# First residual sum held in its PSUM bank while h is made; s_j spread at the seventh FFN block; h's two pairs turned apart, between feed tiles

**Trace summary.** How to read it: one execution, slowest core, us unless ns; L and a number is a source line. 1 busy time by engine, 2 the same in 40 slices (tenths; PEclk the granted TensorE clock), 3 DMA queues, 4 the chain that set the end, 5 groups by cost and what they waited for, 6 DMA issues and landing times.

```text
span 1708.2 us, 34859 instructions
## 1 busy us (share of the span) xinstructions
PE 1560.8 (91%) x10560; PEld 1407.6 (82%) x10560; DVE 1398.3 (82%) x3536; ACT 1218.4 (71%) x2100; POOL 1171.0 (69%) x1570
## 2 busy tenths in 40 slices
PE   3789999999999899999999999989999999999994
PEld 2688888888888888988888898879888888888883
DVE  4778887888888788878888888888888888888862
ACT  4667777877777677767776776767777776777753
POOL 2556776777676666666665665676878778777777
PEclk9899999999999999999999999999999999999997
DMA  6422224223321321121112112212121221212201
GB/s 206 130 93 81 87 76 136 88 75 105 114 79 50 114 85 50 51 99 51 51 65 85 50 51 99 75 50 75 63 99 63 75 75 63 99 63 80 83 26 50
DMA packets 72924, 137.13 MB, mean 80 GB/s; under 512 B 7200, under 2 KB 44960, under 8 KB 72736
## 3 DMA queue, kind: packets, MB, share of 16 engines
q1 hardware_dynamic: 72736, 134.90, 23.1%
HBM read 101.33 MB, written 33.55 MB: 79 GB/s over the span
## 4 chain that ended last, share of the span: by engine, by line
DVE 38%; PE 25%; issue 24%; POOL 6%; ACT 4%; DVEq 1%; DMA 1%; POOLq 0%; ACTq 0%; SPq 0%
PE ps_acc L791 9%; PE ps_hid L726 8%; DVE score L867 6%; DVE hid_lo L945 5%; PE ps_turn L740 5%; DVE h L924 5%; DVE h L929 4%; DVE dot_junk L853 4%; DVE dot_junk L856 3%; POOL h_b L461 3%; DVE y L900 3%; ACT hid_hi L639 2%; DVE stats L909 2%; PE ps_turn L803 2%; DVE mv L913 2%
## 5 line engine op out<-in xcount | busy, mean ns | idle before, releaser
L791 PE MATMUL ps_acc<-w_hi,hid_hi 128*128 128x256 f32 x1536 | 444.2, 289 | 17.5 <-DVE hid_lo L945 17.3
L791 PE MATMUL ps_acc<-w_lo,hid_hi 128*128 128x256 f32 x1536 | 435.7, 284 | 0.0
L791 PE MATMUL ps_acc<-w_hi,hid_lo 128*128 128x256 f32 x1536 | 434.4, 283 | 0.0
L632 ACT ACTIVATE hid<-ps_hid,b_col 128x512 f32<-128x512 f32 x384 | 263.5, 686 | 196.5 <-PE ps_hid L726 196.5
L726 PE MATMUL ps_hid<-ht_hi,w_hi 128*128 128x512 f32 x768 | 316.5, 412 | 0.0
L791 PEld LDWEIGHTS ps_acc<-w_hi,hid_hi 128*128 128x128 f32 x1536 | 291.1, 190 | 23.1 <-DVE hid_lo L945 23.0
L726 PE MATMUL ps_hid<-ht_hi,w_lo 128*128 128x512 f32 x768 | 305.8, 398 | 0.0
L726 PE MATMUL ps_hid<-ht_lo,w_hi 128*128 128x512 f32 x768 | 304.7, 397 | 0.0
L791 PEld LDWEIGHTS ps_acc<-w_hi,hid_lo 128*128 128x128 f32 x1536 | 293.4, 191 | 0.0
L791 PEld LDWEIGHTS ps_acc<-w_lo,hid_hi 128*128 128x128 f32 x1536 | 292.7, 191 | 0.0
L434 POOL TENSOR_TENSOR var<-mv,eps_t 128x2 f32<-128x2 f32 x224 | 69.5, 310 | 321.8 <-DVE mv L913 321.7
(11 more groups left out here) (63 smaller groups left out, 3583.7 us busy)
## 6 DMA issues: line engine op xcount, KB each, us to landing
adj_t<-in_adj SPq DMA_DIRECT2D x16, 1024.0 KB, 6.6
x_mid<-x_new SPq DMA_DIRECT2D x32, 512.0 KB, 3.0
no_edge<-masks SPq DMA_DIRECT2D x32, 512.0 KB, 4.1
x_t<-x_mid SPq DMA_DIRECT2D x32, 512.0 KB, 3.9
x_res<-x_mid SPq DMA_DIRECT2D x32, 512.0 KB, 4.9
x_t<-in_x SPq DMA_DIRECT2D x16, 512.0 KB, 6.2
masks<-no_edge SPq DMA_DIRECT2D x16, 512.0 KB, 2.8
x_res<-in_x SPq DMA_DIRECT2D x16, 512.0 KB, 7.0
```

The source lines that it names most:

```text
L632: nc.scalar.activation(hid[:, k % G_RING, :], ps_hid[k % F1_BANKS][:, :], ACT.Gelu, bias=b1_col[:, u.layer, k:k + 1]).then_inc(hid_set, st ...
L791: mm = nc.tensor.matmul(ps_acc[pair][:, half * D:(half + 1) * D], g[:, k, cols], w[:, k, :], start=(n == 0), stop=(n == len(terms) - 1))
```

**Starting point.**

| what | before |
|---|---|
| time, median of 3 runs | 1708.08 us (1707.8 to 1710.87) |
| the profiled execution: its time, its span | 1709.94 us, 1708.2 us |
| mean granted TensorE clock | 0.983 |
| busy: TensorE / VectorE / ScalarE / GpSimd | 91% / 82% / 71% / 69% |
| chain that ended last: VectorE / TensorE / issue / GpSimd / ScalarE | 38% / 25% / 24% / 6% / 4% |

**Task.**

```python
for l in range(3):
    si = x @ attn_w[l, :d]
    sj = x @ attn_w[l, d:]
    scores = si[:, :, None] + sj[:, None, :] + attn_b[l]
    scores = jnp.where(scores >= 0, scores, 0.2 * scores)
    scores = jnp.where(mask, scores, -jnp.inf)       # mask: adjacency and the diagonal
    attn = jax.nn.softmax(scores, axis=-1)
    agg = jnp.einsum('bij,bjd->bid', attn, x)
    h = layernorm(x + agg, g1[l], beta1[l])
    ff = gelu(h @ W1[l] + b1[l]) @ W2[l] + b2[l]     # 256 -> 1024 -> 256
    x = layernorm(h + ff, g2[l], beta2[l])
# out = layernorm(x_in + x), without gamma and beta
```

**Modification.**

`y1` in SBUF is gone: `residual1` writes its sum back to the half of `ps_acc` that it read, `moments` reads it there, `affine1` centres it in place and writes h to SBUF in its second step. A feed of a pair waits for `h_set` in the place of `y1_set`. On VectorE `affine1` of pair 0 moves into the loop, behind the third score (k = 6), and `shifts` goes behind the residual and moments of pair 1. On TensorE s_j is spread after the seventh hidden block, in the place of the sixth; `turn_h` of pair 0 goes ahead of the third feed tile, that of pair 1 stays ahead of the fourth. A feed takes its terms in another order, with block 7 last. GpSimd makes `rstd1` of pair 0 ahead of its second `hidden_lo`. ScalarE does all four leaky ReLUs ahead of all four exponentials.

```diff
-        y1 = sb("y1", [P, NT, D])
+        def acc(t):
+            return ps_acc[t // 2][:, t % 2 * D:(t % 2 + 1) * D]
 ...
 # GpSimd, slot
                 if old and last(old):
                     scale3(old, 1)
+                if v:
+                    rstd_of(v.at, 0, moments1, mv1, var1, rstd1, rstd1_set, 4)
                 if u:
                     hidden_lo(u, 1)
-                if v:
-                    rstd_of(v.at, 0, moments1, mv1, var1, rstd1, rstd1_set, 4)
 ...
 # ScalarE
-            def exps(u, pair):
-                for t in (2 * pair, 2 * pair + 1):
+            def exps(u):
+                for t in range(NT):
                     act.wait_ge(scored, u.at + steps(t + 1, NT))
                     nc.scalar.activation(score[:, t, :], score[:, t, :], ACT.Prelu, bias=s_i[:, t:t + 1],
                                          alpha=SLOPE).then_inc(leaked, steps(1, NT))
-                if pair == 0:
-                    act.wait_ge(shifted, u.at + UNIT)
+                act.wait_ge(shifted, u.at + UNIT)
 ...
-                for t in (2 * pair, 2 * pair + 1):
+                for t in range(NT):
 ...
 # TensorE, feed
                 if half == 0 and next_unit:
-                    pe.wait_ge(y1_set, next_unit.at + steps(2 * pair + 2, NT))
+                    pe.wait_ge(h_set, next_unit.at + steps(2 * pair + 2, NT))
 ...
-                terms = [(g, w, k) for k in VEC_LO + list(POOL_LO)
+                terms = [(g, w, k) for k in VEC_LO[:-1] + list(POOL_LO) + VEC_LO[-1:]
 ...
 # TensorE, slot
-                    if w and k == 5:
+                    if w and k == 6:
                         spread_sj(w)
                 if u:
                     feed(u, 0, v)
                     feed(u, 1, v)
+                if v:
+                    turn_h(v, 0)
+                if u:
                     feed(u, 2, v)
                 if v:
-                    turn_h(v, 0)
                     turn_h(v, 1)
                 if u:
                     feed(u, 3, v)
 ...
 # VectorE, residual1
-                    v_.scalar_tensor_tensor(out=y1[:, t, :], in0=ps_acc[pair][:, half * D:(half + 1) * D],
-                                            scalar=recip[:, t:t + 1], in1=x_res[:, t, :],
+                    v_.scalar_tensor_tensor(out=acc(t), in0=acc(t), scalar=recip[:, t:t + 1], in1=x_res[:, t, :],
                                             op0=ALU.mult, op1=ALU.add).then_inc(y1_set, steps(1, NT))
 ...
 # VectorE, affine1
-                    v_.scalar_tensor_tensor(out=h[:, t, :], in0=y1[:, t, :], scalar=mv1[:, t, 0:1],
+                    v_.scalar_tensor_tensor(out=acc(t), in0=acc(t), scalar=mv1[:, t, 0:1],
                                             in1=g1_bc[:, u.layer, :], op0=ALU.subtract, op1=ALU.mult)\
 ...
-                    v_.scalar_tensor_tensor(out=h[:, t, :], in0=h[:, t, :], scalar=rstd1[:, t:t + 1],
+                    v_.scalar_tensor_tensor(out=h[:, t, :], in0=acc(t), scalar=rstd1[:, t:t + 1],
                                             in1=beta1_bc[:, u.layer, :], op0=ALU.mult, op1=ALU.add)\
 ...
 # VectorE, slot
                     if v and k == 3:
                         reciprocals(v)
                         residual1(v, 0)
-                        moments(v.at, 0, y1_set, y1, stats1, mv1, moments1)
+                        moments(v.at, 0, y1_set, acc, stats1, mv1, moments1)
                     if w and k >= FT - NT:
                         scores(w, k - (FT - NT))
+                    if v and k == FT - 2:
+                        affine1(v, 0)
+                if v:
+                    residual1(v, 1)
+                    moments(v.at, 1, y1_set, acc, stats1, mv1, moments1)
                 if w:
                     shifts(w)
                 if v:
-                    residual1(v, 1)
-                    moments(v.at, 1, y1_set, y1, stats1, mv1, moments1)
-                if v:
-                    affine1(v, 0)
                     affine1(v, 1)
                 if v:
                     h_lo(v, 0)
                     h_lo(v, 1)
```

More of the change, by code:

```diff
@@ L248, in x_first, with y2_row, x_first_row @@
             return both[:, u.parity]
+        def acc(t):
+            return ps_acc[t // 2][:, t % 2 * D:(t % 2 + 1) * D]
+        def y2_row(t):
+            return y2[:, t, :]
+        def x_first_row(u):
+            return lambda t: x_first(u)[:, t, :]
         def last(u):
@@ L586, in exps @@
                                          alpha=SLOPE).then_inc(leaked, steps(1, NT))
-                if pair == 0:
-                    act.wait_ge(shifted, u.at + UNIT)
-                    if u.has_before():
-                        act.wait_ge(turned, u.at)
-                        act.wait_ge(recip_set, u.at)
-                for t in (2 * pair, 2 * pair + 1):
+                act.wait_ge(shifted, u.at + UNIT)
+                if u.has_before():
+                    act.wait_ge(turned, u.at)
+                    act.wait_ge(recip_set, u.at)
+                for t in range(NT):
                     act.wait_ge(leaked, u.at + steps(t + 1, NT))
@@ L696, in slot @@
                     split_x(w)
-                    for pair in range(NP):
-                        exps(w, pair)
+                    exps(w)
                 if w and w.is_first():
@@ L899, in residual1, with moments @@
                     t = 2 * pair + half
-                    v_.scalar_tensor_tensor(out=y1[:, t, :], in0=ps_acc[pair][:, half * D:(half + 1) * D],
-                                            scalar=recip[:, t:t + 1], in1=x_res[:, t, :],
+                    v_.scalar_tensor_tensor(out=acc(t), in0=acc(t), scalar=recip[:, t:t + 1], in1=x_res[:, t, :],
                                             op0=ALU.mult, op1=ALU.add).then_inc(y1_set, steps(1, NT))
-            def moments(at, pair, ready, y, stats, mv, signal):
+            def moments(at, pair, ready, row, stats, mv, signal):
                 for half in range(2):
@@ L908, in moments @@
                     dve.wait_ge(ready, at + steps(t + 1, NT))
-                    v_.bn_stats(stats[:, t, :], y[:, t, :]).then_inc(signal, steps(1, 8))
+                    v_.bn_stats(stats[:, t, :], row(t)).then_inc(signal, steps(1, 8))
                 for half in range(2):
@@ L960, in slot @@
                 if old and last(old) and not u:
-                    moments(at_last(old), 1, y3_set, x_first(old), stats3, mv3, moments3)
+                    moments(at_last(old), 1, y3_set, x_first_row(old), stats3, mv3, moments3)
                 if v:
@@ L966, in slot @@
                     residual2(prev, 0)
-                    moments(prev.at, 0, y2_set, y2, stats2, mv2, moments2)
+                    moments(prev.at, 0, y2_set, y2_row, stats2, mv2, moments2)
                 if v:
@@ L975, in slot @@
                         residual2(prev, 1)
-                        moments(prev.at, 1, y2_set, y2, stats2, mv2, moments2)
+                        moments(prev.at, 1, y2_set, y2_row, stats2, mv2, moments2)
                     if w and k in (1, 2):
@@ L999, in slot @@
                 if prev and last(prev):
-                    moments(at_last(prev), 0, y3_set, x_first(prev), stats3, mv3, moments3)
+                    moments(at_last(prev), 0, y3_set, x_first_row(prev), stats3, mv3, moments3)
             slots(slot)
```

**Outcome.** New time over old: 1.0833, so slower.

The changed kernel takes 1853.0 us (median of 4 runs, 1843.05 to 1854.67) where the one before takes 1707.94 us in the same session: 1.0833 times as long (95% interval 1.0793 to 1.0874), 145 us more. The profiled execution has a span of 1852.4 us and a mean granted TensorE clock of 0.932, where it was 0.983.

A forecast was written before the change was run, and what follows sets the result against it. The prediction took TensorE to bound a slot: +1.7 us of new wait less 0.6 us gained gives +1.1 us a slot (+1.4 in the last layer), 57 us over 48 slots, so 1765 us, range 1738 to 1790.

The forecast's parts named there:

- 111 us of idle time before the change: TensorE over the run: idle about 111 us, 54.9 before the turns of h and 39.0 before s_j is spread.
- That the first feed tile (FFN output tile) would wait for h: TensorE's first feed tile: held until h of pair 0 is made, starting at 886.1 rather than 884.39, 1.7 us later.
- That VectorE's work ahead of the affine keeps its length: VectorE before `affine1` of pair 0: some ten microseconds of gapless work not shortened, affine begun at 884.46, h about 886.05.
- The sum of 1.1 us a slot: TensorE per slot: +1.7 us wait less 0.6 us gained behind it; +1.4 in the last layer; 57 us over 48 slots.
- The affine of pair 1 at about 0.88 a pair from PSUM: VectorE's affine of pair 1: falls from 1.85 and 1.82 to about 0.88, ready about 892, third tile asking about 892.4.
- The way to the other side: VectorE reaches `affine1` ahead of the feed, GpSimd conflicts gone; both waits (54.9 + 39.0 us) go: 1614 us; chance of faster 0.13.

**Why the prediction had the direction and not the size.**

The main cause of the loss: in the changed kernel TensorE's first FFN output tile waits, nearly every slot, for VectorE's h of pair 0 (162.0 us in all, 3.3 us in one piece in the slot read, near 880 us of the run), and behind most of these idle stretches TensorE's clock is at half for a while. Idle time rose by 84.1 us, and TensorE's busy time, for the same instructions, by 60.1 us; that is the whole loss. With that h made earlier, by the move of one call ahead of 2.1 us of VectorE's other work, the kernel took 1712.6 us: 140 of the 145 us came back. The prediction was 1765 us, slower by 57; measured were 1853 us, slower by 145.

The prediction starts from 111 us of idle time before the change. That is the sum of three waits (54.9, 39.0 and 17.3 us); span less busy time, the idle time was 147.4 us.

- *That the first feed tile (FFN output tile) would wait for h, since the sum stays in its bank until then*: right. Before the change TensorE waited 54.9 us ahead of h's turns and 39.0 us ahead of s_j; after it, 6.9 and 12.4 us, and 162.0 us ahead of the feeds. When VectorE made h of pair 0 a block earlier, the kernel took 1712.6 us. That is at the level of before: even then the waits that the change removes are paid back at the feeds (91.1 us). But the hold is only one of two ways to the wait. With the sum back in SBUF and the affine left at its new place the kernel still took 1839.9 us: the same tile then waited for the low part of block 7, which VectorE makes behind that affine (148.3 us).
- *That VectorE's work ahead of the affine keeps its length*: wrong, the smaller part of the miss. In the slot read the feed started 22.6 us after the slot's start, where 21.65 was forecast. VectorE's low part of block 6 took 1.55 us in place of 0.72, while GpSimd, which now makes its `rstd` first, was working on SBUF; over the run all these low parts took 268.7 us, before 226.1. With GpSimd's order put back the conflict met block 4 in place of block 6, and the time stayed (1859.5 us).
- *The sum of 1.1 us a slot (1.7 us of wait less 0.6 us gained behind it; 1.4 us in the last layer), with every matmul at its speed of before*: the step that failed. Nothing in it asked what a wait does to the clock; that term was put at nothing, and it measured 60.1 us. The idle time, 84.1 us in place of the 57 forecast, is the rest of the miss of 88 us. In the slot read 25 matmuls started 0.213 us apart and not 0.12: 25 x 0.093 = 2.3 us. The slot took 37.5 us; 34.2 was forecast, and 0.9 + 2.3 is nearly all of the difference. Not every slot paid that: in 6 of 34 with a wait of that length the clock was at 1.00 behind it. With 24 matmuls that nobody reads put into the wait the clock stayed at 0.984 and the kernel took 1791.5 us, 61.5 less, though the feed waited for the same h.
- *The affine of pair 1 at about 0.88 a pair from PSUM, in time for the third tile*: right (0.89 and 0.87), and the second turn waited for nothing. There was luck in the timing: this h was there at 892.17 and the third tile came at 894.54, but 2.3 us of that lead came from the slow clock. Where h of pair 0 was made a block earlier and the clock stayed up, the third tile waited 0.67 us.
- *The way to the other side, VectorE early enough that nothing stalls*: did not come about; where VectorE came 2.1 us earlier by order, 91.1 us of waits were left.

That one piece of idle time costs more than two is shown by a pair of runs. With the sum in SBUF and the affine behind the loop, TensorE stood idle 205.1 us, in the first two layers mostly in pieces of 1.4 and 1.6 us before the two turns of a slot: clock 0.985, 1764.9 us. With the turns side by side it was idle 214.2 us, in the first two layers mostly in one piece of 3.2 us a slot: clock 0.955, 1806.6 us in the profiled execution and 1821.5 us in the median of four. Between the profiled executions, 9 us of the difference is idle time and 32 us is busy time.

The Trainium skill, "TensorE: Matmul & The Clock Gate", section "HAM oscillation — how this bites in real kernels", describes this: a wait in front of every tile that throttles TensorE again each time, so that every tile starts at the lower clock. This trace agrees in the slot read: 0.50 from 885.9 to 891.2, at the upper level before and after. It doesn't hold for every tile here: behind 6 of 34 such waits the clock was at 1.00.

**What to carry to other kernels.**

Before an engine's input is freed later, write down when the other engine reaches the freeing instruction in its fixed order, and when the waiting one asks: the difference is a new wait, whatever older waits it swallows. Where the engine that waits is TensorE, count the matmuls behind a long wait at half speed as well (25 of them behind 3.3 us in the slot read), and prefer two short waits to a long one (here 1.4 and 1.6 us left the clock up). A dependence that is lifted helps only if the work that stood in its way is not also ahead of the next thing needed, here block 7.

**What the runs showed of the hardware.**

- Waits of 1.1 to 1.7 us left the granted clock at its upper level: 1.00 in the 4 us behind each of 34 with the affine a block earlier, and behind each of 68 with the affine behind the loop and the turns apart. Of 11 waits of 1.9 us in the former, 4 were followed by 0.57 to 0.65. Waits of about 3 us and more, one a slot, were mostly followed by the lower level, but not always: behind those of 3.2 to 3.5 us the 4 us were at 1.00 in 6 of 34 in the changed kernel and in 9 of 30 with the turns side by side. Executions differ by it too: the changed kernel's quickest run (1843.05 us) had a mean clock of 0.941, the others 0.932 to 0.935.
- One step of the affine, two instructions of 128x256 with two SBUF inputs, took 0.88 us while GpSimd did only its steps of 128x2, and 1.34 to 1.92 us, in two of the runs 3.42 and 3.46 us, beside GpSimd's larger work on SBUF. With its tensor in PSUM it took 0.86 to 0.89 us beside such work, also when it wrote back to the bank that it read. The Trainium skill, "GPSIMD Engine Reference", section "1. Specifications", says that GpSimd shares its SBUF interfaces with VectorE and that they contend where VectorE has two SBUF inputs; the rows agree.
